# Stacked query and key rows laid out contiguously in DRAM, loaded by the whole group into two buffers

**Profile.** The page is one execution under the profiler, slowest core; times in us unless marked ns, Lnnn a source line. Parts: engine busy times, 40 slices in busy tenths (PEclk is TensorE's granted clock), DMA queues, the critical chain, the costliest instruction groups (busy, mean ns, idle before and its releaser), DMA issues.

```text
span 2045.8 us, 36636 instructions
## 1 busy us (share of the span) xinstructions
PE 1808.4 (88%) x11912; PEld 1552.9 (76%) x11912; DVE 1536.8 (75%) x4747; ACT 1058.7 (52%) x2212; POOL 582.9 (28%) x647
## 2 busy tenths in 40 slices
PE   2588888988888885389999999999999999999994
PEld 1477676766676674378888888888888888888884
DVE  2699888898998885467776787776888766777654
ACT  1587777777777772434443445443444433444322
POOL 5344454555444533222120211211121110111000
PEclk9788989898889986689999999999999999999996
DMA  4999999999999972435353545535465443545315
GB/s 125 157 182 180 174 203 165 177 170 174 193 175 174 194 95 92 161 131 173 118 191 104 186 164 184 193 126 173 138 234 190 156 138 118 207 140 195 96 59 180
DMA packets 230124, 326.55 MB, mean 160 GB/s; under 512 B 17840, under 2 KB 182832, under 8 KB 227888
## 3 DMA queue, kind: packets, MB, share of 16 engines
q1 hardware_dynamic: 229936, 324.22, 64.7%
HBM read 231.88 MB, written 92.27 MB: 158 GB/s over the span
## 4 chain that ended last, share of the span: by engine, by line
PE 56%; DMA 1%; SPq 1%; POOL 1%; DVE 1%; ACT 0%; issue 0%; DVEq 0%; ACTq 0%
PE e_y L940 6%; PE e_y L939 6%; PE e_y L938 6%; PE e_g L921 6%; PE e_g L922 6%; PE e_g L923 6%; PE e_u L921 6%; PE e_u L923 6%; PE e_u L922 6%; PE e_beside L958 2%; PE e_beside L980 2%; POOL e_xlo L1113 1%; SPq L861 0%; PE e_beside L965 0%; DMA y<-e_cy 0%
## 5 line engine op out<-in xcount | busy, mean ns | idle before, releaser
L1086 ACT ACTIVATE e_hh<-e_g 128x512 f32<-128x512 f32 x256 | 153.1, 598 | 533.7 <-PE e_g L923 533.7
L501 ACT ACTIVATE a_prob<-a_negs,a_negmax 128x128 f32<-128x128 f32 x1024 | 326.2, 391 | 135.0 <-DVE a_negmax L573 133.2
L1263 DVE TENSOR_TENSOR e_hh<-e_u,e_hh 128x512 f32<-128x512 f32 x256 | 176.8, 691 | 288.3 <-PE e_u L923 287.5
L1107 POOL TENSOR_TENSOR e_xr<-e_xf,e_xr 128x256 fp32r<-128x256 f32 x128 | 108.8, 879 | 645.3 <-ACT e_xr L1009 645.3
L939 PE MATMUL e_y<-e_wlo,e_hhi 128*128 128x256 f32 x1024 | 289.7, 283 | 0.0
L940 PE MATMUL e_y<-e_whi,e_hlo 128*128 128x256 f32 x1024 | 289.5, 283 | 0.0
L938 PE MATMUL e_y<-e_whi,e_hhi 128*128 128x256 f32 x1024 | 288.5, 282 | 0.6 <-DVE e_hlo L1269 0.6
L1177 DVE TENSOR_TENSOR e_wlo<-e_stage,e_whi 128x1024 fp32r<-128x1024 f32 x192 | 242.9, 1266 | 3.6 <-ACT e_whi L1003 3.5
L401 PE MATMUL a_score<-a_kb,a_qs 128*128 128x256 f32 x512 | 163.7, 404 | 91.2 <-DVE a_negmax L573 64.5
L573 DVE CUSTOM_DVE_ANT_0 a_negs<-a_score,a_far 128x128 f32<-128x128 f32 x1024 | 234.1, 284 | 0.6 <-issue 0.5
L1003 ACT ACTIVATE e_whi<-e_stage 128x1024 fp32r<-128x1024 f32 x192 | 202.0, 1053 | 39.1 <-DMA e_stage<-wu 39.1
(11 more groups left out here) (140 smaller groups left out, 3829.0 us busy)
## 6 DMA issues: line engine op xcount, KB each, us to landing
e_stage<-wg SPq DMA_DIRECT2D x64, 512.0 KB, 6.2
e_stage<-wu SPq DMA_DIRECT2D x64, 512.0 KB, 5.2
e_stage<-wd SPq DMA_DIRECT2D x64, 512.0 KB, 5.4
a_qs<-q_scratch SPq DMA_DIRECT2D x192, 128.0 KB, 8.3
a_kb<-k_scratch SPq DMA_DIRECT2D x192, 128.0 KB, 8.9
k_scratch<-a_kx SPq DMA_DIRECT2D x32, 512.0 KB, 10.3
q_scratch<-a_qx SPq DMA_DIRECT2D x32, 512.0 KB, 6.8
rows_in<-e_gx SPq DMA_DIRECT2D x16, 1024.0 KB, 3.8
```

Of the source, the lines that this page charges most:

```text
L501: end = nc.scalar.activation(prob[:, u % 4, h, :], negs[:, u % 2, h, :], ACT.Exp, scale=-1.0, bias=negmax[:, u % 2, h:h + 1])
```

**Starting point.**

| quantity | value |
|---|---|
| median of 3 runs | 2048.34 us (2044.5 to 2055.86) |
| profiled execution | 2047.52 us, its span 2045.8 us |
| PE / DVE / ACT / POOL busy, whole span | 88% / 75% / 52% / 28% |
| stretch 200 to 300 us: PE / DVE / ACT / POOL busy | 86.14 / 89.66 / 74.91 / 45.41 us of 100 |
| stretch 200 to 300 us: DMA share, rate, granted clock | 1.02, 173 GB/s, 0.91 |
| stretch 850 to 2045 us: PE busy, DMA share | 1150.52 us of 1195, 0.47 |
| `qs` from scratch | 192 transfers of 128.0 KB, 8.3 us to landing |
| `kb` from scratch | 192 transfers of 128.0 KB, 8.9 us |
| `kx` to scratch, `qx` to scratch | 32 each, 512.0 KB, 10.3 us and 6.8 us |

**Reference program.**

```python
x = x + tanh(g_xattn[0]) * attention(layernorm(x), ctx, mask, Wq, bq, Wk, bk, Wv, bv, Wo, bo)   # 16 heads of 16 channels
x = x + tanh(g_ffn[0]) * expert_choice_ffn(layernorm(x), gate_w, w_gate, w_up, w_down)          # 8 experts, 32 tokens of each sequence
...
q = (x @ Wq.T + bq).reshape(B, Sq, 16, 16)     # k from ctx in the same way
score = einsum("bqhd,bkhd->bhqk", q, k) / 4 + (1 - mask) * -1e9
out = einsum("bhqk,bkhd->bqhd", softmax(score), v)
```

**Patch.** The scratch gets a new layout, `[group parity, chunk, e, n, d, j, token]`, in which the three stacked blocks are stored one behind the other. q and k leave SBUF in three stores of 256 KB to a chunk in place of one of 512 KB (the block that is wanted twice is written twice), and come back in 8 transfers to a group in place of 24, each of 48 partitions with 8 KB in one piece in DRAM for a partition. The columns of Wq and Wk and their biases are permuted on the way in, so that a partition is (e, d, j). `qs` and `kb` hold a whole group in each of their two buffers, twice the size of before; a group's transfers are all issued at step 9 of its round. To make room, `prob` has three buffers in place of four, and `oT` is the tile `xnT`, with two more waits on ACT.

```diff
-        qs = [r_.sb(f"qs{i}", [P, DC, 4, 2 * S], F32R) for i in range(2)]
-        kb = [r_.sb(f"kb{i}", [P, DC, 4, 2, 2 * S], F32R) for i in range(2)]
+        qs = [r_.sb(f"qs{i}", [P, DC, 4, T], F32R) for i in range(2)]
+        kb = [r_.sb(f"kb{i}", [P, DC, 4, 2, T], F32R) for i in range(2)]
...
-        prob = r_.sb("prob", [P, 4, HU, S], F32)
+        prob = r_.sb("prob", [P, 3, HU, S], F32)
...
-        oT = r_.sb("oT", [P, DC, T], F32)
+        oT = xnT
...
-        heads_v = {"q": q_dram.rearrange("g x c (j e d) t -> g x e d (c j) t", e=2, d=DH),
-                   "k": k_dram.rearrange("g x c (j e d) t -> g x e d (c j) t", e=2, d=DH)}
+        write_v = {n: dram.rearrange("g c e n d j t -> g c n e (d j) t") for n, dram in (("q", q_dram), ("k", k_dram))}
+        read_v = {n: dram.rearrange("g c e n d j t -> g c e (n d) j t") for n, dram in (("q", q_dram), ("k", k_dram))}
...
-            def spread_half(g, half):
-                sp.wait_ge(q_stored, 32 * (g + 1))
-                sp.wait_ge(k_stored, 32 * (g + 1))
-                if g:
-                    sp.wait_ge(score_full, (g - 1) * U + (half + 1) * U // 2)
-                t = slice(half * 2 * S, (half + 1) * 2 * S)
-                for e in range(2):
-                    for n in range(3):
-                        rows = slice(e * 64 + n * DH, e * 64 + (n + 1) * DH)
-                        sp.dma_start(raw(qs[half][rows]).rearrange("d c j t -> d (c j) t"), heads_v["q"][g % 2, STACK["q"][n], e][:, :, t]).then_inc(spread[half], 16)
...
+            def spread_group(g):
+                sp.wait_ge(q_stored, 96 * (g + 1))
+                sp.wait_ge(k_stored, 96 * (g + 1))
+                if g >= 2:
+                    sp.wait_ge(score_full, (g - 1) * U)
+                for ch in range(DC):
+                    for e in range(2):
+                        rows = slice(e * 64, e * 64 + 3 * DH)
+                        sp.dma_start(raw(qs[g % 2][rows, ch]), read_v["q"][g % 2, ch, e]).then_inc(spread[g % 2], 16)
+                        sp.dma_start(raw(kb[g % 2][rows, ch, :, e, :]), read_v["k"][g % 2, ch, e]).then_inc(spread[g % 2], 16)
...
-                    if 0 <= r - 1 < G:
-                        spread_half(r - 1, 1)
...
-                        sp.dma_start(dram[r % 2, :, i].rearrange("x p t -> p x t"), raw(tile[:, i])).then_inc(stored, 16)
+                        for n, x in enumerate(STACK[name]):
+                            sp.dma_start(write_v[name][r % 2, i, n], raw(tile[:, i, x])).then_inc(stored, 16)
...
-                    spread_half(r, 0)
+                    spread_group(r)
...
-                if u % (U // 2) == 0:
-                    pe.wait_ge(spread[half], 16 * 12 * (g + 1))
+                if u % U == 0:
+                    pe.wait_ge(spread[g % 2], 16 * 8 * (g // 2 + 1))
...
-                if u >= 4:
-                    act.wait_ge(pT_full, u - 3)
+                if u >= 3:
+                    act.wait_ge(pT_full, u - 2)
...
+                    if g >= 3:
+                        act.wait_ge(wo_full, (g - 2) * 2)
                     nc.scalar.activation(xnT[:, i, :], ps[:], ACT.Copy).then_inc(xnT_out, 1)
...
+                    act.wait_ge(q_full, min(g + 3, G) * 2)
                     nc.scalar.activation(oT[:, i, :], ps[:], ACT.Identity, bias=bvT[:, i:i + 1]).then_inc(oT_out, 1)
...
-    q_dram = nc.dram_tensor("q_scratch", [2, 2, DC, P, T], F32, kind="Internal").ap()
-    k_dram = nc.dram_tensor("k_scratch", [2, 2, DC, P, T], F32, kind="Internal").ap()
+    q_dram = nc.dram_tensor("q_scratch", [2, DC, 2, 3, DH, 4, T], F32, kind="Internal").ap()
+    k_dram = nc.dram_tensor("k_scratch", [2, DC, 2, 3, DH, 4, T], F32, kind="Internal").ap()
...
+    by_pair = np.arange(D).reshape(DC, 4, 2, DH).transpose(0, 2, 3, 1).reshape(D)
...
+        "wqT": n(L0_xattn_Wq).T[:, by_pair], "wkT": n(L0_xattn_Wk).T[:, by_pair], "wvT": n(L0_xattn_Wv).T, "woT": n(L0_xattn_Wo).T,
+        "bq": n(L0_xattn_bq)[by_pair], "bk": n(L0_xattn_bk)[by_pair], "bv": n(L0_xattn_bv), "bo": n(L0_xattn_bo),
```

More of the change, by code:

```diff
@@ L270, in _ @@
             sp.dma_start(bo[:], a["bo"].partition_broadcast(P)).then_inc(const_loaded, 16)
-            def spread_half(g, half):
-                sp.wait_ge(q_stored, 32 * (g + 1))
-                sp.wait_ge(k_stored, 32 * (g + 1))
-                if g:
-                    sp.wait_ge(score_full, (g - 1) * U + (half + 1) * U // 2)
-                t = slice(half * 2 * S, (half + 1) * 2 * S)
-                for e in range(2):
-                    for n in range(3):
-                        rows = slice(e * 64 + n * DH, e * 64 + (n + 1) * DH)
-                        sp.dma_start(raw(qs[half][rows]).rearrange("d c j t -> d (c j) t"), heads_v["q"][g % 2, STACK["q"][n], e][:, :, t]).then_inc(spread[half], 16)
-                        sp.dma_start(raw(kb[half][rows, :, :, e, :]).rearrange("d c j t -> d (c j) t"), heads_v["k"][g % 2, STACK["k"][n], e][:, :, t]
-                                     ).then_inc(spread[half], 16)
+            def spread_group(g):
[8 more added lines that the diff above has]
+                        sp.dma_start(raw(kb[g % 2][rows, ch, :, e, :]), read_v["k"][g % 2, ch, e]).then_inc(spread[g % 2], 16)
             def step(r, s, n):
@@ L303, in step @@
                     sp.dma_start(x_res[:], x_v[r - 2]).then_inc(xres_loaded, 16)
-                for name, at, dram, tile, split, stored in (("k", 4, k_dram, kx, k_split, k_stored), ("q", 6, q_dram, qx, q_split, q_stored)):
+                for name, at, tile, split, stored in (("k", 4, kx, k_split, k_stored), ("q", 6, qx, q_split, q_stored)):
                     if s in (at, at + 1) and 0 <= r < G:
@@ L307, in step @@
                         if r >= 2:
-                            for half in range(2):
-                                sp.wait_ge(spread[half], 16 * 12 * (r - 1))
+                            sp.wait_ge(spread[r % 2], 16 * 8 * (r // 2))
                         sp.wait_ge(split, r * 2 + i + 1)
-                        sp.dma_start(dram[r % 2, :, i].rearrange("x p t -> p x t"), raw(tile[:, i])).then_inc(stored, 16)
+                        for n, x in enumerate(STACK[name]):
+                            sp.dma_start(write_v[name][r % 2, i, n], raw(tile[:, i, x])).then_inc(stored, 16)
                 if s == 9 and 0 <= r < G:
-                    spread_half(r, 0)
+                    spread_group(r)
                 if s == 12 and 0 <= r - 2 < G:
@@ L393, in scores @@
                 g, b, m = u // U, u % U // UB, u % UB
-                half, ch, t = b // 2, m // 2, slice((b % 2) * S, (b % 2 + 1) * S)
-                if u % (U // 2) == 0:
-                    pe.wait_ge(spread[half], 16 * 12 * (g + 1))
+                ch, t = m // 2, slice(b * S, (b + 1) * S)
+                if u % U == 0:
+                    pe.wait_ge(spread[g % 2], 16 * 8 * (g // 2 + 1))
                 if u >= 2:
@@ L400, in scores @@
                     j = (m % 2) * 2 + i
-                    end = nc.tensor.matmul(score_ps[u % 2][:, 2 * i:2 * i + 2, :], qs[half][:, ch, j, t], kb[half][:, ch, j, :, t],
+                    end = nc.tensor.matmul(score_ps[u % 2][:, 2 * i:2 * i + 2, :], qs[g % 2][:, ch, j, t], kb[g % 2][:, ch, j, :, t],
                                            start=True, stop=True)
@@ L409, in transposes @@
                 for h in range(HU):
-                    end = nc.tensor.transpose(pT_ps[u % 2][:, h, :], prob[:, u % 4, h, :], c["id32"][:])
+                    end = nc.tensor.transpose(pT_ps[u % 2][:, h, :], prob[:, u % 3, h, :], c["id32"][:])
                 end.then_inc(pT_full, 1)
@@ L497, in exps @@
                 act.wait_ge(negs_ready, u + 1)
-                if u >= 4:
-                    act.wait_ge(pT_full, u - 3)
+                if u >= 3:
+                    act.wait_ge(pT_full, u - 2)
                 for h in range(HU):
-                    end = nc.scalar.activation(prob[:, u % 4, h, :], negs[:, u % 2, h, :], ACT.Exp, scale=-1.0,
+                    end = nc.scalar.activation(prob[:, u % 3, h, :], negs[:, u % 2, h, :], ACT.Exp, scale=-1.0,
                                                bias=negmax[:, u % 2, h:h + 1])
@@ L520, in read @@
                     if g:
-                        act.wait_ge(k_stored, 32 * g)
+                        act.wait_ge(k_stored, 96 * g)
                     nc.scalar.activation(kx[:, i, 0, :], ps[:], ACT.Identity, bias=bqk[:, 1, i:i + 1]).then_inc(khi_ready, 1)
@@ L525, in read @@
                     if g:
-                        act.wait_ge(q_stored, 32 * g)
+                        act.wait_ge(q_stored, 96 * g)
                     nc.scalar.activation(qx[:, i, 0, :], ps[:], ACT.Identity, bias=bqk[:, 0, i:i + 1]).then_inc(qhi_ready, 1)
@@ L1307 @@
     n = np.asarray
+    by_pair = np.arange(D).reshape(DC, 4, 2, DH).transpose(0, 2, 3, 1).reshape(D)
     arrays = {
```

(4 more changed lines are left out.)

**Predicted.** In the attention DVE, busy about 90 of every 100 us, was taken to bound, not the occupied DMA engines; the experts stay untouched on PE. Sum: 2048.3 + 10.4 (memsets) - 6 (transfers) + 1 (buffers), about 2053 us, range 2039 to 2074.

**Effect.** New time over old: 1.4307, so slower.

The changed kernel takes 2931.17 us, the median of 4 runs (2929.23 to 2933.29), against 2047.41 us before: 1.4307 times the time, 95% interval 1.4263 to 1.4351. That is 884 us more.

The account below looks back on a forecast made before the run.

Parts of the forecast that it names:

- the cost of the stores: Attention, each group: 1 MB more to store was to take about 4 us.
- At most the 10 us of score waits lie on the path: Attention: score waits total 30.2 us, 20.0 us filling group 0's pipe; late stacks cost 15 later groups about 10 us.
- The prediction's slow case: Attention: whole-group stacks landing 1.5 us late 15 times give 2075 us; slower by over 0.5% had chance 0.30.
- The 6 us that its sum takes off for faster transfers: Attention, steady state: cheaper stack loads, less the longer stores, gain 6 us; nothing gained at the fill.
- The loads run at 350 GB/s: Attention: a group's 3 MB of stacks take 9 us at 350 GB/s, against about 26 us at the low rate.
- The memsets: Kernel opening: the qs and kb memsets double and the first load waits behind them, 10.4 us more on the path.
- the third `prob` buffer and the shared tile: Attention: the third prob buffer and shared oT tile wait for things long done, costing 0 to 1 us.

**Why the prediction was wrong.**

**The main cause is the shape of the stores, which the prediction never looked at.** The step that failed is the cost of the stores. It was priced by bytes: 1 MB more to a group, about 4 us at the rate of other large transfers. From a group's first store to its first load 64.8 us pass in the changed kernel and 14.9 us before, about 50 us more in each of 16 groups. In the changed kernel a store's DRAM side is 2 x 64 x 512, and it ran at 51 GB/s with 13.1% of the DMA engines' time taken; the 3 MB of a group took 61 us where some 15 us are enough. The loads of a group wait for its stores, and the scores for the loads, so this was on the path in each of 16 groups. Cutting each store in two along its outermost dimension, with the same bytes and addresses, brought 2931 us down to 2186 us. Giving the kernel before stores with 2 rows outermost, and nothing else of the change, brought it from 2043 us (a control with as many stores to the same addresses) to 2567 us. With 4 rows outermost the time was 2445 us and the rate about 100 GB/s. The Trainium skill, "DMA: Bandwidth & Descriptors", section "Why a DMA increments its semaphore by 16 and not by 1", states the rule: the number of DMA engines is the largest up to 16 that divides the outermost dimension of both sides. By it 2, 4 and 16 engines carried the three shapes. The runs agree: the time taken was that of 2.1 and of 4.0 engines at 2 and 4 rows, at about 26 GB/s an engine, and between the kernel of 2567 us and its control the packets under 512 B differ by 14 for each store, as with 2 engines against 16. No view names the engine of a packet.

**"At most the 10 us of score waits lie on the path" was read too widely.** That bounded what could be gained from faster transfers. It bounded nothing on the other side. A group of the kernel before took some 45 us with its DMA engines occupied to 1.0 of the time, so 50 us more in the chain of stores and loads passes nearly whole into the time of a group: 99.95 us in the changed kernel. The prediction's slow case, stacks late by 1.5 us 15 times, had the right place and was far too small: 22.5 us in all, where the waits for `kb` came to 915.3 us in 16. The 6 us that its sum takes off for faster transfers were counted, not worked out from rows, and nothing was gained in the changed kernel.

**"The loads run at 350 GB/s" failed too.** The prediction read the 112 to 117 GB/s of the old loads as the price of small pieces. Pieces of 8 KB did not bring 350: loads of 48 partitions ran at 150 GB/s, and cut down to 16 partitions, with the long pieces kept, at 108 to 127 GB/s as before. The fast transfers of the kernel before, which served as the model, all touch 128 partitions, and the fastest were not loads: its slices of 374 to 402 GB/s are those in which the old stores of q ran, issued as this row of its queue shows.

```profile
436.80 4.29 SPq L311 DMA_DIRECT2D q_scratch<-a_qx  x2
```

So the rate that was to make the loads cheap was that of the very stores whose shape the change gave up. With the stores mended this second fault is most of what is left: the kernel at 2186 us waits 163.2 us for `kb`, some 9 us in a group of 51.8 us, since the 3 MB need 20 us and must all land before the first unit of the group. With rows 32 to 47 not loaded (the third product of the split left out) it took 2058.7 us. The Trainium skill, "SBUF — State Buffer", section "Door 1: The DMA port swizzle", has a rule for this: a partition and the one 32 above it share one of 16 ports on the DMA side. By it 16 partitions reach 4 ports, 32 reach 8, and 48 reach the same 8 with four of them doubly loaded; at its 435 GB/s for 16 ports I estimate 109, 218 and 163 GB/s. The traces show about 115, about 205 and about 150 GB/s, in the same order and near in size; and the mended stores, which read 64 partitions each, ran at 205 GB/s as well. For loads, that the ports are the reason is inferred from this fit; no run moved equal counts of partitions to other ports. For stores the fit is no evidence. The queue issued one mended store in about 0.6 us, and 128 KB in 0.6 us are 218 GB/s whatever the ports allow; and in the control of 2043 us, stores of 32 partitions each, issued in turn over all four quarters of the partitions while earlier transfers were still under way, ran at 393 GB/s. So the partitions of one transfer do not fix the rate of several in flight, and why the loads, which also alternate between two parts of SBUF, stayed at 150 GB/s is open.

**The memsets were right.** They run from 5.04 to 25.84 us in the changed kernel, from 5.04 to 15.44 us before: 10.4 us more, as summed. The timeline of GpSimd in the changed kernel, 0 to 35 us:

```profile
5.04 3.51 POOL L326 MEMSET a_qs<- 128x4096 f32 x1 [1.52 <-POOLq L104]
8.49 6.92 POOL L327 MEMSET a_kb<- 128x8192 f32 x1
...
25.84 0.10 POOL L328 MEMSET a_eps<- 128x4 f32 x1
```

**No cost of the third `prob` buffer and the shared tile is shown.** With both faults of the transfers out of the way the kernel took 2058.7 us, 11 us above the 2048.0 us of the kernel before on that chip, and the memsets account for 10.4 us of them. The remainder is smaller than the spread of single runs (2043 to 2052 us for the kernel before on another chip), and that kernel also loads less, so neither a small gain nor a small cost is shown.

The account of the 2931 us: 2047 us before; 745 us from the shape of the stores; about 128 us from the loads of 48 partitions, of which a part is the bytes that the last run left out; about 10 us of memsets.

**What to carry to other kernels.**

Before pricing a transfer by its bytes, write out the shape of both its sides after adjacent dimensions have merged, and look at the outermost one: a layout that is contiguous for the reader can leave the writer with 2 rows outermost, and the writer then holds everything behind it. In a profile the sign is a flat low rate (51 GB/s here) with one or two tenths of the DMA engines' time taken while the core waits for that same queue; cutting the transfer along the short dimension costs more issues, about 0.6 us of the queue each here, and cured it. When a rate is borrowed from another transfer, take one that goes the same way and touches as many partitions, not only one with pieces as long.

**What the runs showed that was not expected.**

- Loads into part of the partitions have rates of their own: about 115 GB/s for 16, 150 for 48 and 205 for 32. 48 partitions were slower than 32.
- Stores from part of the partitions ran at 205 GB/s with 64 partitions each, but at 393 GB/s with 32 each in the control, near the 400 GB/s of the old stores from 128. So the mended stores may still be mended further; no run tried it in the changed kernel.
- The control, with 16 stores of 128 KB to a group in place of 4 of 512 KB and gaps in the scratch, took 2043.26 us; the kernel before took 2043.11 to 2052.18 us on that chip. Twelve more issues to a group did not show in the time.
- While the core waited, the granted clock fell as well: 0.66 over 300 to 700 us in the changed kernel, where PE was busy for 158.93 of 400 us, against 0.91 before with 340.80 of 400 us. This is no second cause of weight: PE's busy time over the span is 1807.7 us, before 1808.4 us.
